# Attention masks from array quadrants, and first-tile value products in column halves

## The edit

The mask of one score bank was one product over the whole array. It is now two for each bank, one for each half of the queries, and each uses one quadrant of 64 rows by 64 columns; bank 0 takes rows 0 to 63 and bank 1 rows 64 to 127. As the contraction runs over the rows of a quadrant, a copy of the mask with its two halves exchanged is needed, `mask_turned`, which two more transfers on GpSimd's queue load at the start. The values of t = 0 are now computed in two column halves, as those of t = 1 were. The order of calls is unchanged.

```diff
+        mask_turned = sb("mask_turned", [128, 2, 128], BF16)
...
             pool.dma_start(mask[:, :, :], a["c_mask"].rearrange("p (t m) -> p t m", t=2)).then_inc(s_cast, 16)
+            for r in range(2):
+                pool.dma_start(mask_turned[64 * r:64 * r + 64, :, :],
+                               a["c_mask"][64 - 64 * r:128 - 64 * r, :].rearrange("p (t m) -> p t m", t=2)
+                               ).then_inc(s_cast, 16)
...
-            def mask_scores(t, hp):
-
-                pe.matmul(sc[hp][:, :], identb[:, :],
-                          mask[:, t, :].unsqueeze(1).broadcast_to([128, 4, 128]),
-                          start=True, stop=False, skip_group_check=True)
+            def mask_scores(t):
+
+                for w in range(2):
+                    for hp in range(2):
+                        rows = slice(64 * hp, 64 * hp + 64)
+                        pe.matmul(sc[hp][64 * w:64 * w + 64, :], identb[rows, rows],
+                                  (mask if w == hp else mask_turned)[rows, t, :].unsqueeze(1)
+                                  .broadcast_to([64, 4, 128]), start=True, stop=False, skip_group_check=True)
...
-                    pe.wait_ge(s_cast, 16)
+                    pe.wait_ge(s_cast, 48)
...
-                for hp in range(2):
-                    mask_scores(0, hp)
+                mask_scores(0)
...
-                for hp in range(2):
-                    mask_scores(1, hp)
+                mask_scores(1)
...
-                    if t == 0:
-                        last = pe.matmul(op[hp][:, cols], pT[hp][:, k, :], vs[e % 2][:, 0, h, :],
-                                         start=True, stop=True)
-                    else:
-                        for w in range(2):
-                            last = pe.matmul(op[hp][64 * w:64 * w + 64, cols],
-                                             pT[hp][:, k, 64 * w:64 * w + 64],
-                                             vs[e % 2][:, 1 + w, h, :], start=True, stop=True)
+                    for w in range(2):
+                        last = pe.matmul(op[hp][64 * w:64 * w + 64, cols],
+                                         pT[hp][:, k, 64 * w:64 * w + 64],
+                                         vs[e % 2][:, 1 + w if t else 0, h, :], start=True, stop=True)
                 last.then_inc(o_done, 1)
```

## The program it belongs to

```python
bk, bv = (look_around(bk), look_around(bv))       # a window and the one before it
sim = jnp.einsum('bhwid,bhwjd->bhwij', bq, bk)
mask = (i < j) | (i > j + WINDOW) | (j == -1)
sim = jnp.where(mask, -jnp.finfo(sim.dtype).max, sim)
attn = jax.nn.softmax(sim, axis=-1)
out = jnp.einsum('bhwij,bhwjd->bhwid', attn, bv)
```

## Baseline

| what | value |
|---|---|
| median of 3 runs | 348.8 us (348.48 to 348.92) |
| the profiled execution: its time / its span on the slowest core | 349.1 us / 347.2 us |
| TensorE products busy over the span | 328.6 us (95%) |
| VectorE / ScalarE / GpSimd busy over the span | 277.2 / 260.3 / 201.0 us |
| one slot, 233.60 to 255.40 us: TensorE products busy | 21.80 of 21.80 us |
| the same slot: VectorE / ScalarE / GpSimd busy | 18.89 / 19.48 / 11.49 us |
| the same slot: granted TensorE clock | 1.00 |

### Its profile

The page is one execution under the profiler, slowest core; times in us unless marked ns, Lnnn a source line. Parts: engine busy times, 40 slices in busy tenths (PEclk is TensorE's granted clock), DMA queues, the critical chain, the costliest instruction groups (busy, mean ns, idle before and its releaser), DMA issues.

```text
span 347.2 us, 8390 instructions; the slowest of 8 cores (343.2 to 347.2 us)
## 1 busy us (share of the span) xinstructions
PE 328.6 (95%) x3093; PEld 232.8 (67%) x3093; DVE 277.2 (80%) x497; ACT 260.3 (75%) x520; POOL 201.0 (58%) x240
## 2 busy tenths in 40 slices
PE   8899999999999999998799999999999999998865
PEld 6676565544465454555577888878888788876744
DVE  1787786787999999898989789798897988975612
ACT  2756775979766579647697988979889798896633
POOL 3037596779999999965657445474444742430000
PEclk9898999999999999999999999999999999999986
DMA  6873000000000000000000000000000000000000
GB/s 132 216 241 78 3 2 1 4 0 2 2 2 2 0 4 2 2 0 0 2 2 3 2 2 0 3 1 2 2 1 2 1 2 3 16 2 18 0 17 15
DMA packets 10487, 6.83 MB, mean 20 GB/s; under 512 B 4833, under 2 KB 9423, under 8 KB 10447
## 3 DMA queue, kind: packets, MB, share of 16 engines
q1 hardware_dynamic: 10007, 6.10, 6.7%
q0 software_dynamic: 144, 0.07, 0.3%
q10 hardware_dynamic: 296, 0.13, 0.1%
HBM read 5.83 MB, written 0.52 MB: 18 GB/s over the span
## 4 chain that ended last, share of the span: by engine, by line
PE 42%; issue 6%; POOL 2%; ACT 2%; DVE 0%; POOLq 0%; ACTq 0%
PE bank L1944 13%; PE dbu L1984 9%; PE bank L2105 4%; PE bank L2082 3%; PE bank L2152 3%; PE dbu L2025 2%; PE dbu L2043 2%; PE bank L2086 2%; PE dbu L2005 2%; PE bank L2113 1%; PE bank L2114 1%; PE bank L2120 1%; POOL rot_a L585 1%; ACT pr L953 1%; ACT L1148 0%
## 5 line engine op out<-in xcount | busy, mean ns | idle before, releaser
L546 POOL TENSOR_TENSOR hst<-hst,cs 128x1024 f32<-128x1024 f32 x30 | 70.5, 2359 | 12.6 <-ACT cs L740 4.7
L1937 PE MATMUL bank<-hst,ident 128*128 128x512 f32 x128 | 60.2, 597 | 0.3 <-POOL hst L546 0.3
L953 ACT ACTIVATE pr<-dbu,nb,rn 128x128 f32<-128x128 f32 x128 | 48.3, 465 | 4.1 <-DVE nb L1420 3.3
L731 ACT ACTIVATE dA<-delta,a_neg 128x510 f32<-128x510 f32 x64 | 42.1, 710 | 12.3 <-DVE hst L1289 7.4
L1944 PE MATMUL bank<-wqkv,hT 128*128 128x512 f32 x144 | 48.0, 443 | 0.5 <-DVE rot_b L1393 0.5
L1300 DVE TENSOR_TENSOR_SCAN hst<-dA,dbu 128x1024 f32<-128x1024 f32 x16 | 36.6, 2286 | 11.3 <-PE dbu L1910 9.8
L585 POOL TENSOR_TENSOR rot_a<-rot_a,rot_b 128x512 f32<-128x512 f32 x32 | 40.9, 1280 | 7.8 <-DVE rot_b L1393 6.6
L1937 PEld LDWEIGHTS bank<-hst,ident 128*128 128x128 f32 x128 | 23.7, 190 | 22.7 <-issue 20.4
L1289 DVE TENSOR_TENSOR_SCAN hst<-dA,dbu 128x512 f32<-128x512 f32 x32 | 37.4, 1207 | 1.1 <-PE bank L1937 0.6
L1944 PEld LDWEIGHTS bank<-wqkv,hT 128*128 128x128 f32 x144 | 25.2, 189 | 7.2 <-issue 2.2
L618 POOL TENSOR_TENSOR hf<-a_hf,hf 128x256 fp32r<-128x256 f32 x8 | 5.8, 727 | 40.6 <-DVE a_hf L1457 40.6
(11 more groups left out here) (214 smaller groups left out, 748.6 us busy)
## 6 DMA issues: line engine op xcount, KB each, us to landing
wqkv_whole<-in_wqkv SPq DMA_DIRECT2D x2, 768.0 KB, 7.0
w_whole<-in_w SPq DMA_DIRECT2D x2, 341.0 KB
w_conv<-in_conv_w SPq DMA_DIRECT2D x1, 512.0 KB, 8.7
wo<-in_wo SPq DMA_DIRECT2D x1, 512.0 KB
out<-so SPq DMA_DIRECT2D x4, 128.0 KB, 1.8
xin<-in_x SPq DMA_DIRECT2D x2, 128.0 KB, 2.7
w_in<-in_W_in SPq DMA_DIRECT2D x1, 256.0 KB, 5.0
wmod<-in_wmod SPq DMA_DIRECT2D x1, 256.0 KB, 3.9
```

What stands on the lines that cost most here:

```text
L546: pool.tensor_tensor(tile, tile, seqs(cs[weighed_before(g) % 2][:, :]).unsqueeze(2).broadcast_to([128, 2, HALVES, SEQ]), ALU.mult).then_in ...
L731: last = act.activation(dA[r][:, :, k, 1:], seqs(delta[pair][:, k, :])[:, :, 1:], ACT.Exp, scale=a_neg[:, k, n:n + 1])
L953: last = act.activation(pr[hp][:, k, :], sc[hp][:, k * 128:(k + 1) * 128], ACT.Exp, scale=rn[e % 2][t][:, h:h + 1], bias=nb[hp][:, k:k + 1])
L1937: last = pe.matmul(seqs(yp[k][:, :]), ident[:, :], hst[n % RING][:, :, k, :], start=(n == 0), stop=(n == STATE - 1))
```

## Expected

The prediction took a loop through exponentials, far mask, far scores, centering, a_sq and ScalarE's queue as the bound; 0.22 us of mask and 0.1 us of lateness gave 0.32 us a slot, 2.6 us over eight: 346.1 us, range 343.2 to 348.2.

## Measured

The edit saved 0.61% of the run time.

The changed kernel takes 346.47 us (345.80 to 346.75, median of 4) against 348.8 us for the kernel before (348.48 to 348.92, median of 3): the medians lie 2.3 us apart. A fourth execution of the kernel before, at 369.13 us, fell in a slower state of the chip and is left out. The ratio is 0.9939 with a 95% interval of [0.9926, 0.9951] (the two medians alone give 0.9933, inside it), so the changed kernel is 0.61% faster.

The account below looks back on a forecast made before the run.

Parts of the forecast that it names:

- TensorE does not set the pace alone: Whole slot: 9.4 us over eight items would come only if TensorE alone set the pace, which was not expected.
- the value halves and the near mask buy little: First-tile value calls (0.74 us a slot of TensorE) and near mask (0.22 us): savings mostly turn into waiting.
- the far mask waits for ScalarE's exponentials: Ahead of the far mask: exponentials end at 249.76, its weight load starts only at 249.99, so TensorE is hardly late.
- The loop's far end: Behind the far mask: far scores, then centering, then a_sq, for which ScalarE waits, then ScalarE's queue.
- the far mask's saving counts in full: At the far mask, on the claimed loop: its whole 0.22 us comes off each slot.
- 0.22 us from the mask: Far mask: quadrants overlap, so its 0.45 us should halve, 0.22 us less a slot.
- 0.10 us of lateness: Far mask's first product: at 250.15 against about 250.05 after the load; some 0.1 us comes off the loop.
- the slot's gain eight times: Whole kernel: 0.32 us a slot off the loop, 2.6 us over eight.
- The work that the change would take off TensorE: Per slot: 0.74 us from value calls and 0.22 us for each of two mask stages, given as 1.17 us.
- The second-tile value calls, taken as the price: Value products: second-tile calls in column halves take 0.54 us each, against first-tile calls of 0.98 and 0.84 us.
- The two added mask loads: Start of GpSimd's queue: they stand ahead of work that waits for a load anyhow, put at 0 us.

## Afterwards

### Why the prediction was right, and where a step was not

- The main cause of the outcome: the far mask in quadrants shortens far mask and far scores by 0.35 us (1.56 to 1.21), and the stretch ahead of them grows by 0.08 us. Both lie on the loop that sets the slot: ScalarE's queue for 9.89 us, then a product of VectorE, then TensorE from the third gate block of the feed-forward to the centering of the next norm. A slot falls from 21.79 to 21.52 us. With the far mask alone in quadrants the kernel took 346.34 us (ratio 0.9942) and its slot 21.52 us, the same as with the whole change (346.47 us, 0.9939).
- The prediction said that TensorE does not set the pace alone, and that the value halves and the near mask buy little: right. With the value halves alone the kernel took 348.13 us against 348.34 for the kernel before (ratio 0.9998, interval [0.9982, 1.0013]), and its slots 21.78 us on average. What they save stands beside 9.89 us of ScalarE's work that TensorE waits for anyway. With both masks in quadrants and no value halves it took 346.66 us and its slot 21.52 us, so the near mask, added to the far one, moved nothing either.
- The prediction held that the far mask waits for ScalarE's exponentials, and put these on the loop: this step was wrong, and so was taking the 0.23 us between the end of the exponentials and the mask's weight load, with the exponentials named as what ended the loader's idle time, for a wait. With one of four projection products left out (0.43 us of TensorE's work; the kernel took 343.32 us), the slot fell further, to 21.23 us, and the mask's load came 0.05 us after the exponentials. In the kernel before it came 0.23 us after them, so they had some 0.18 us to spare and TensorE was the later one; the prediction had TensorE 0.1 us late on top of a binding wait. The loop goes into TensorE 8 us earlier, at the third block of the feed-forward's gate products, which needs a product (`mid`) that VectorE makes from ScalarE's first activations of the feed-forward. The block starts 0.15 us after that product in both kernels. In the changed kernel an idle copy that cost ScalarE 0.18 us ahead of those activations lengthened every slot by 0.19 us; one that delayed only the exponentials, by 0.10 us, lengthened none.
- The loop's far end, from the far scores over the centering to ScalarE's squares (a_sq), was right. That the far mask's saving counts in full was right but for the 0.08 us that came back ahead of it. The slot's gain was forecast as 0.32 us and measured as 0.27, but the terms were others. Forecast were 0.22 us from the mask and 0.10 us of lateness. Measured in the chain of waits were 0.11 us from the mask (0.45 to 0.34) and 0.16 us from the far scores behind it (1.03 to 0.87), which the prediction did not have. The lateness gave nothing.
- The prediction took the slot's gain eight times, 2.6 us. The traces show it in five full slots (1.31 us) and once more behind them (0.30 us), and not in the stretch between the first two far scores (17.92 us before, 17.94 after): 1.6 us. What it did not have is 0.31 us from the value halves in the last item, where TensorE is not ahead of the others (15.71 to 15.40 us between the last two centerings; with the value halves alone also 15.40, with the far mask alone 15.70). The remaining 0.38 us of the profiled executions lie before the first full slot and behind the last centering, within what cores of one execution differ by.
- So that the time came within 0.4 us of the 346.1 us forecast is partly luck: a mask gain twice too large, a lateness that was none and two slots too many stand against gains that were not foreseen. (The prediction's own sum, 348.8 less 2.6, gives 346.2.)
- The work that the change would take off TensorE was too large at 1.17 us a slot (its terms add up to 1.18). From neighbour to neighbour in the traces it is 0.27 us (far mask and scores), 0.10 us (near mask), 0.21 us (first value call, 1.77 to 1.56 between the key transposes and the value rows) and 0.05 us (second, 2.05 to 2.00), 0.63 us together. The second-tile value calls, taken as the price, run one behind the other in one shape; a first-tile call stands alone between full-array products, and the gate products behind one of them went from 0.75 to 0.92 us.
- The two added mask loads at the start were put at 0 us, and no cost of theirs shows. They take GpSimd 1.06 us, but what follows still waited for the centering matrix (1.66 us of idle time on the profiled core, 1.45 us before). The copies behind that wait started at 5.28 us on the profiled core against 4.00 us before, but over all eight cores at 4.21 to 5.50 us against 4.00 to 5.84 us. The first near mask started at 156.14 us against 155.88, less than cores differ by.

### What to carry to other kernels

In a software-pipelined kernel, write down the starts of the instructions at which one engine waits for another and follow them round until the loop closes. If the stretches add up to the slot in both kernels, as 21.79 and 21.52 us do here, the loop says which of TensorE's calls count, even where TensorE shows no idle time at all.

A releaser named beside an idle time is not yet a wait that binds. Compare the distance from the releaser's end with the shortest distance that the same pair has anywhere (0.05 us here): what is longer is slack. Multiply a slot's gain by the slots that the loop really sets, six of the eight here.

Where the order allows it, give neighbouring products the same tile shape. The rows here read as if a change of shape costs at its boundary: the far mask, changed to the shape of the scores behind it, returned 0.27 us, and the near mask, which differs from both neighbours, 0.10 us. No run isolates this.

### What the runs showed of the hardware

- At most changes of TensorE's tile shape the weight loader idles where it otherwise runs ahead: 0.17 us ahead of the value halves, of the near mask in quadrants and of the centering behind the far scores, 0.23 us between the near mask in quadrants and the scores of 64 rows by 128 columns. Behind the value halves, back to the full array, it is 0.07 us.
- The four bf16 mask products of 512 columns in quadrants start within 0.01 us of each other, with records of 0.40 us, and together add 0.34 us to the chain, against 0.45 us for two full-array ones. So they overlap, but the pair of masks is not done twice as fast.
- The Trainium skill's page "TensorE: Matmul & The Clock Gate", section "Part 3: Packing small matmuls — row/col tiling", has products in different tiles of the array start some 4 ns apart. The trace agrees, to its 0.01 us: the four of one mask start between 249.27 and 249.28 us.
- Activations of ScalarE overlap: a copy whose record is 0.30 us long held the queue up for 0.18 us, and one of 0.21 us for 0.10 us. The Trainium skill's page "ScalarE: Activation LUTs", section "What ACT_TABLE_LOAD costs", has back-to-back activations overlap by about 93 ns. The trace agrees: the first copy starts 0.10 us before the record ahead of it ends (260.72, 260.82), and the exponentials start 0.11 us before the second copy ends (268.99, 269.10).
- TensorE's records show no idle time at the third gate block in the kernel before, although it waited there. The end of a product's record is modelled, and a wait of some 0.07 us (an estimate, 0.51 less 0.44 us between starts) disappears in it.
